# Three-tile blocks of the spline sums: matmuls of one sum first, those of the other behind them; VectorE's two steps placed apart

## The diff under test

TensorE adds a block's three tiles to `PU` at their places in the loop, as before. It no longer adds a tile to `PF` right behind that; once the block's third tile is in `PU`, it adds all three to `PF`, one after the other. The semaphore of the finished tile (`s_sum`, which ScalarE's squares count) goes up at the matmuls into `PF`. VectorE's `add_spline` becomes `add_line` (the product, from `PU`) and `add_level` (the addition, from `PF`), and some other VectorE work is put between the two: a clamp, the layer-2 statistics, half of the layer-1 statistics. `add_line(i, 2)` now comes ahead of `add_x1(i + 2, (3,))`, `back_stats` ahead of `clamp(i, 9)`, and `clamp(i + 1, 0)` ahead of `row_stats_end`. The numbers of operations on each engine stay the same.

```diff
--- before.py
+++ after.py
@@ -1635,19 +1635,19 @@
                     dve.tensor_tensor(part, block_bank("x1", i, b)[:, :].rearrange("q (g w o) -> q g w o", g=2, o=4), part,
                                       ALU.add).then_inc(s_x1, 1)
 
-            def normalise(i):
+            def normalise(i, half):
 
                 xi = XT[i % 3].rearrange("q (w h d) -> q d w h", h=H, d=PAIR)
-                for half in range(2):
-                    for b in (2 * half, 2 * half + 1):
-                        k, before, use = bank_of("turn", i, b)
-                        dve.wait_ge(free[k], before + 1)
-                    for d2 in range(PAIR):
-                        ins = dve.bn_stats(bn1[:, d2, half * 6:half * 6 + 6], xi[:, d2, half * 8:half * 8 + 8])
-                ins.then_inc(s_bn1, 1)
-                dve.wait_ge(s_bn1, i + 1)
-                parts = bn1[:].rearrange("q d (n s) -> q d n s", s=3)
-                dve.tensor_reduce(ms1[:], parts[:, :, :, 1], AX_X, ALU.add).then_inc(s_ms1, 1)
+                for b in (2 * half, 2 * half + 1):
+                    k, before, use = bank_of("turn", i, b)
+                    dve.wait_ge(free[k], before + 1)
+                for d2 in range(PAIR):
+                    ins = dve.bn_stats(bn1[:, d2, half * 6:half * 6 + 6], xi[:, d2, half * 8:half * 8 + 8])
+                if half == 1:
+                    ins.then_inc(s_bn1, 1)
+                    dve.wait_ge(s_bn1, i + 1)
+                    parts = bn1[:].rearrange("q d (n s) -> q d n s", s=3)
+                    dve.tensor_reduce(ms1[:], parts[:, :, :, 1], AX_X, ALU.add).then_inc(s_ms1, 1)
 
             def deviations(i):
 
@@ -1712,18 +1712,27 @@
                 dve.tensor_scalar(WK[n % 3].rearrange("q (w f) -> q w f", w=4), TT[:, :, b * 512:b * 512 + 512],
                                   low[:, g:g + 1], high[:, g:g + 1], ALU.max, ALU.min).then_inc(s_w, 1)
 
-            def add_spline(i, b):
+            def add_line(i, b):
 
                 p = i % 2
                 if b == 0:
                     dve.wait_ge(s_lines, 2 * i + 2)
                 xi = XT[i % 3][:, b * 512:b * 512 + 512].rearrange("q (w h d) -> q d w h", h=H, d=PAIR)
-                ui, fi = [t[:, :].rearrange("q (w h d) -> q d w h", h=H, d=PAIR) for t in (PU, PF)]
+                ui = PU[:, :].rearrange("q (w h d) -> q d w h", h=H, d=PAIR)
                 ub = UB[:].rearrange("q d (w h) -> q d w h", h=H)
+                if b or not first(i):
+                    dve.wait_ge(s_x2, 8 * i + 2 * b)
                 dve.wait_ge(s_sumu, 4 * i + b + 1)
                 for d2 in range(PAIR):
                     dve.scalar_tensor_tensor(ub[:, d2], ui[:, d2], slope[p][:, d2:d2 + 1], xi[:, d2], ALU.add,
                                              ALU.mult).then_inc(s_ub, 1)
+
+            def add_level(i, b):
+
+                p = i % 2
+                xi = XT[i % 3][:, b * 512:b * 512 + 512].rearrange("q (w h d) -> q d w h", h=H, d=PAIR)
+                fi = PF[:, :].rearrange("q (w h d) -> q d w h", h=H, d=PAIR)
+                ub = UB[:].rearrange("q d (w h) -> q d w h", h=H)
                 dve.wait_ge(s_sum, TILES * i + KG * b + KG)
                 for d2 in range(PAIR):
                     dve.wait_ge(s_ub, 8 * i + 2 * b + d2 + 1)
@@ -1749,7 +1758,8 @@
                 row_stats_start(dve, st, i, X3[i][:, :])
 
             add_x1(0, (0, 1, 2, 3))
-            normalise(0)
+            normalise(0, 0)
+            normalise(0, 1)
             deviations(0)
             variance1(0)
             scale_in(0)
@@ -1759,27 +1769,33 @@
 
             for i in range(OP):
                 if not first(i):
-                    add_spline(i - 1, 3)
+                    add_line(i - 1, 3)
                 if not last(i):
-                    normalise(i + 1)
+                    normalise(i + 1, 0)
+                if not first(i):
+                    add_level(i - 1, 3)
+                if not last(i):
+                    normalise(i + 1, 1)
                 if not first(i):
                     signs(i - 1)
                 if not last(i):
                     deviations(i + 1)
                 for n in (3, 4, 5):
                     clamp(i, n)
-                add_spline(i, 0)
+                add_line(i, 0)
                 if not last(i):
                     variance1(i + 1)
                 clamp(i, 6)
+                add_level(i, 0)
                 clamp(i, 7)
                 if not last(i):
                     scale_in(i + 1)
                 clamp(i, 8)
-                add_spline(i, 1)
-                clamp(i, 9)
+                add_line(i, 1)
                 if not first(i):
                     back_stats(i - 1)
+                clamp(i, 9)
+                add_level(i, 1)
                 if not end(i):
                     add_x1(i + 2, (0, 1))
                 clamp(i, 10)
@@ -1788,18 +1804,22 @@
                 clamp(i, 11)
                 if not first(i):
                     row_stats_middle(dve, st, i - 1)
+                add_line(i, 2)
                 if not end(i):
                     add_x1(i + 2, (3,))
-                add_spline(i, 2)
+                if not last(i):
+                    clamp(i + 1, 0)
                 if not first(i):
                     row_stats_end(dve, st, i - 1, (i - 1) % 2)
+                add_level(i, 2)
                 if not last(i):
-                    for n in range(3):
+                    for n in (1, 2):
                         clamp(i + 1, n)
                 if not first(i):
                     spectra(i - 1)
 
-            add_spline(OP - 1, 3)
+            add_line(OP - 1, 3)
+            add_level(OP - 1, 3)
             signs(OP - 1)
             back_stats(OP - 1)
             row_stats_middle(dve, st, OP - 1)
@@ -1938,7 +1958,7 @@
                                     start=(n == 0), stop=False, is_transpose=True, skip_group_check=True)
                 ins.then_inc(s_t, 1)
 
-            def add_up(i, n):
+            def add_u(i, n):
 
                 b, g = n // KG, n % KG
                 squared(pe, i, n)
@@ -1949,6 +1969,10 @@
                                     start=(g == 0), stop=(g == KG - 1), tile_position=(0, w4 * C))
                 if g == KG - 1:
                     ins.then_inc(s_sumu, 1)
+
+            def add_f(i, n):
+
+                b, g = n // KG, n % KG
                 if g == 0 and (n > 0 or not first(i)):
                     pe.wait_ge(s_x2, 8 * i + 2 * b)
                 for w4 in range(4):
@@ -2028,7 +2052,10 @@
             back0(2)
             for i in range(OP):
                 for n in range(TILES):
-                    add_up(i, n)
+                    add_u(i, n)
+                    if n % KG == KG - 1:
+                        for m in range(n - KG + 1, n + 1):
+                            add_f(i, m)
                     if n == 0 and not first(i):
                         mean2_tensor(i - 1)
                     if n == 0 and not end(i) and not first(i):
```

## The computation

```python
x = x + _L0_conv_ref(_gn(x), ...)                # low-frequency product in the 3-D spectrum
x = x + _L1_conv_ref(_gn(x), L1_conv_grid, L1_conv_W)
x = x + _L2_conv_ref(_gn(x), ...)                # 3x3 convolution of sign(x)
x = x + _L3_conv_ref(_gn(x), L3_conv_W)          # low-frequency product in the 2-D spectrum

def _L1_conv_ref(x, grid, W):
    bases = _spline_bases(x, grid, SPLINE_ORDER)  # order 3, 12 knots, 8 bases
    return jnp.einsum('...ck,ck->...c', bases, W)
```

## Where the time went without the edit

| | |
|---|---|
| median of 3 runs | 837.27 us (835.38 to 838.43) |
| the profiled execution | 838.03 us |
| its span | 836.2 us (slowest core; the cores lie from 822.3 to 836.2 us) |
| granted TensorE clock, mean of each core | 0.874 to 0.893 |
| busy over the whole span | PE 644.1, DVE 530.3, ACT 285.0, POOL 285.2 us |
| L1948, matmuls into PU, first and last start | 578.0 and 752.9 us |

### Its profile

How to read it: one execution, slowest core, us unless ns; L and a number is a source line. 1 busy time by engine, 2 the same in 40 slices (tenths; PEclk the granted TensorE clock), 3 DMA queues, 4 the chain that set the end, 5 groups by cost and what they waited for, 6 DMA issues and landing times.

```text
span 836.2 us, 20678 instructions; the slowest of 8 cores (822.3 to 836.2 us)
## 1 busy us (share of the span) xinstructions
PE 644.1 (77%) x8775; PEld 425.7 (51%) x8775; DVE 530.3 (63%) x1077; ACT 285.0 (34%) x474; POOL 285.2 (34%) x321
## 2 busy tenths in 40 slices
PE   9999998788556577666566665577899988999667
PEld 5787777666333244343344442263345343457666
DVE  4888887679453666564656575345989687734214
ACT  3555555531110111110111101023868576733111
POOL 6898886599996000000000000006312224010000
PEclk9999999999877878785888676676999999999998
DMA  8999999797999999999999999446564434534453
GB/s 272 321 336 334 333 337 340 248 315 242 314 346 330 334 344 343 341 340 318 344 342 339 341 341 332 138 130 180 133 164 102 127 88 127 160 116 103 103 161 145
DMA packets 46999, 211.29 MB, mean 253 GB/s; under 512 B 16488, under 2 KB 27080, under 8 KB 33468
## 3 DMA queue, kind: packets, MB, share of 16 engines
q1 hardware_dynamic: 39606, 199.83, 73.3%
q0 software_dynamic: 2528, 6.25, 2.7%
q10 hardware_dynamic: 4774, 3.89, 1.6%
HBM read 183.22 MB, written 9.44 MB: 230 GB/s over the span
## 4 chain that ended last, share of the span: by engine, by line
DMA 35%; PE 29%; DVE 9%; issue 6%; ACT 1%; SPq 1%; ACTq 0%; POOL 0%; DVEq 0%; POOLq 0%
DMA O_four<-in_L_conv_w 19%; DMA L_w<-in_L_conv_w 14%; PE B_pm L941 6%; PE C_pu L1948 5%; PE C_pf L1955 4%; PE L_pd L324 3%; PE C_pa L1857 2%; PE C_pb L1912 1%; DVE C_wk L1712 1%; PE C_pa L1897 1%; PE C_pa L2016 1%; DVE O_four L1712 1%; PE C_pa L1978 1%; DVE C_ub L1725 1%; PE C_pb L1842 1%
## 5 line engine op out<-in xcount | busy, mean ns | idle before, releaser
L844 DVE TENSOR_TENSOR B_cross<-B_pm,L_diag 128x1024 f32<-128x1024 f32 x63 | 77.1, 1224 | 125.9 <-PE B_pm L941 124.3
L725 POOL DMA_DIRECT2D K_im<-K_y_last x2 | 1.4, 680 | 274.0 <-ACT K_y_last L808 274.0
L849 DVE TENSOR_REDUCE B_r<-B_cross 128x128 f32<-128x1024 f32 x63 | 76.9, 1220 | 2.2
L941 PE MATMUL B_pm<-L_w,B_sz 128*32 128x256 f32 x608 | 50.3, 486 | 35.2 <-DMA L_w<-in_L_conv_w 33.9
L941 PE MATMUL B_pm<-L_w,L_shared 128*32 128x256 f32 x608 | 48.8, 477 | 35.5 <-DMA L_w<-in_L_conv_w 35.5
L614 PE MATMUL A_ph<-A_fh,L_once 128*64 128x68 f32 x1664 | 63.3, 225 | 7.6 <-POOL L_once L497 3.7
L614 PEld LDWEIGHTS A_ph<-A_fh,L_once 128*64 128x64 f32 x1664 | 57.9, 137 | 17.1 <-POOL L_once L497 6.0
L1563 ACT ACTIVATE C_square<-C_wk,K_shut 128x2048 f32<-128x2048 f32 x32 | 63.1, 1995 | 7.3 <-DVE C_wk L1712 7.3
L1948 PE MATMUL C_pu<-C_square,K_cb 128*32 128x512 f32 x384 | 55.5, 643 | 12.7 <-DVE C_ub L1725 11.2
L808 ACT ACTIVATE B_sz<-L_pd 32x256 f32<-32x256 f32 x64 | 23.9, 374 | 118.0 <-PE L_pd L324 116.6
L434 ACT ACTIVATE L_shared<-A_ph 128x340 f32<-128x340 f32 (+1 forms) x96 | 46.3, 483 | 39.7 <-PE A_ph L614 27.1
(11 more groups left out here) (229 smaller groups left out, 1273.1 us busy)
## 6 DMA issues: line engine op xcount, KB each, us to landing
L_w<-in_L_conv_w SPq DMA_DIRECT2D x34, 2048.0 KB, 27.7
O_four<-in_L_conv_w SPq DMA_DIRECT2D x22, 2048.0 KB, 27.7
L_once<-in_x SPq DMA_DIRECT2D x12, 1024.0 KB, 19.5
O_four<-in_x SPq DMA_DIRECT2D x10, 1024.0 KB, 19.2
L_w<-in_x SPq DMA_DIRECT2D x10, 1024.0 KB, 19.4
L_w<-in_L_conv_w SPq DMA_DIRECT2D x12, 512.0 KB, 19.6
C_copies<-C_xt SPq DMA_DIRECT2D x40, 128.0 KB, 4.0
O_four<-in_L_conv_w SPq DMA_DIRECT2D x8, 512.0 KB, 17.8
```

Of the source, the lines that this page charges most:

```text
L844: dve.tensor_tensor(cross[:], P_m[u % 2][:, :].rearrange("p (n b) -> p n b", b=8), l0.diag[:].unsqueeze(1).broadcast_to([128, 128, 8]), AL ...
L849: dve.tensor_reduce(R[t % 2][:, 2 * half:2 * half + 2].rearrange("p k s o -> p (k s o)"), cross[:], AX_X, ALU.add).then_inc(s_r, 1)
L941: ins = pe.matmul(P_m[u % 2][kg * 32:kg * 32 + 32, at:at + 256], SZ[kw % 2][:, 2 * half + k2, hh * 4 + kg, 2 * s:2 * s + 2] .rearrange("p ...
```

## On the chip

The edit cost 1.2% of the run time.

The changed kernel takes 848.49 us (844.63 to 850.96, 4 runs) where the kernel before takes 836.96 us: 1.0124 times as long, 95% interval 1.009 to 1.0159. The profiled execution took 844.63 us, its span is 842.4 us (cores 833.8 to 842.4).

The account below looks back on a forecast made before the run. TensorE was taken as nearest to a bound. About 4 us from the earlier clamp and 4 us from covered waits, less 3 us for later work, gave net 5 us faster, 832.3 us; range 827.5 to 839 us.

Parts of the forecast that it names:

- What bounds the stretch: From 578 to 755 us TensorE is nearest to a bound, 162.1 of 177 us busy; only its 15 us standing can be won.
- The waits for the product UB would go for the larger part: TensorE's 8 waits before a block's first matmul into PU, 11.2 us in all, would mostly go, covered by matmuls into PF.
- This would bring 4 us: Waits of TensorE for the product UB that the deferred PF matmuls cover would save 4 us.
- The strongest slower way: square buffers held too long, 842 us: Squares wait for later PF matmuls: ScalarE loses 0.6 us in each of 16 blocks, net 5 us lost; slower by over 0.5%: 0.14.
- The earlier clamp would bring 1.3 us in each of three pairs: A 1.32 us clamp runs in VectorE's 4.46 us idle before 658.12, bringing its chain forward; about 4 us over three pairs.
- less 3 us for what comes later: Cost of 3 us: last PU product ahead of layer 0's output addition, and block 3's addition later by half the statistics.

## Review

### Why the prediction was wrong

The forecast was 832.3 us, in a range from 827.5 to 839 us; measured were 848.49 us, slower than before by 1.24% (0.9 to 1.6%).

The main cause of the slower time is one swap in VectorE's order: the layer-2 statistics of the pair before (`back_stats`) were put ahead of the clamp of tile 9. VectorE then waits up to 2.9 us for ScalarE's last copy of the convolution and spends 3.6 us on statistics before it clamps tile 9; ScalarE's square of that tile comes late, the copies of layer 3's row transform stand behind the square, and TensorE waits 4.43 us for them in each of two pairs, 8.9 us in all. With that swap alone taken back the kernel took 841.81 us, 1.0039 of before (1.0015 to 1.0063) instead of 1.0124. With that swap alone made in the kernel before, it took 1.007 (1.0049 to 1.009).

- **What bounds the stretch.** TensorE was named, 162.1 of 177 us busy. That holds. The stage, the time from the first to the last start of the matmuls into PU (median of the cores), was 170.5 us before. In the three kernels that lost over 0.5% it is 6.6 to 9.9 us longer, and each of them shows the new wait on TensorE at 2.4 us or more.
- **The waits for the product UB would go for the larger part.** They did: 11.2 us became 4.1 us in the changed kernel, 4.2 us with TensorE's new matmul order and VectorE's old one.
- **This would bring 4 us.** It brought none. With the matmul order alone the kernel took 0.9991 of before (0.9961 to 1.0021), for a buffer of squares is now held until its block's third tile is in PU and its own matmuls into PF are done. ScalarE, which never waited for a matmul into PF before, waited 20.1 us, and its squares and copies came late. What TensorE waits for ScalarE within the stage rose from 1.5 to 8.7 us, as much as the waits for UB had fallen. With a fifth buffer beside the matmul order that was 5.7 us and the time was 0.9942 (0.9928 to 0.9956), and the fifth buffer in the kernel before gave 1.0 (0.9976 to 1.0023). So the size, some 5 us, was near, but it takes a buffer that the change doesn't have. The Trainium skill, "Perfetto Trace Analysis", section "Identifying Performance Opportunities", says of a gap that repeats on the engine that should be saturated that it can mean too few buffers. The pair of runs with and without the fifth buffer fits, with a difference: the 20.1 us stood on ScalarE and not on TensorE, the busiest engine.
- **The strongest slower way: square buffers held too long, 842 us.** The mechanism is real, by the 20.1 and 25.4 us of waits, and a buffer more is worth 0.49 percentage points with the matmul order alone, 0.37 in the changed kernel. But alone it only cancels the gain, and it is not the main part of the loss: the changed kernel with a fifth buffer still took 1.0087 (1.0053 to 1.0122), with waits for the copies of 4.17 and 2.57 us. It had been priced at 0.6 us in each of 16 blocks, 9.6 us; 0.49 points are 4.1 us.
- **The earlier clamp would bring 1.3 us in each of three pairs.** It did not. In the pair that the forecast showed, the clamp of 1.38 us did run ahead of the step of the row statistics that ends VectorE's long wait (a reduction, L130). But the addition of block 2, which had stood ahead of that step, now stands behind it. From that reduction to the product that TensorE waits for it was 16.3 us before and is 15.9 us now, so 0.4 us came of the 1.3. The forecast counted what moved forward and not what moved back.
- **The step that failed: "less 3 us for what comes later".** It counted the last product ahead of the addition to layer 0's output, where TensorE's wait did grow (1.73 to 2.57 us in one pair), and the later addition of block 3. It left out the third move, statistics ahead of clamp 9, although the diff shows it. Both operations are VectorE's and both had to be done; the step took a swap of two such for free. What the swap does is read on the engines behind: who waits for clamp 9, and what stands behind that in its order.
- **The clock.** No term stood for it, and it is about half of the loss. Before, the row transform's 64 matmuls took 2.08 us and the next 8 into PU 1.06 us; behind one gap of 4.43 us they took 3.68 and 1.94 us, 2.5 us more. On all 8 cores both gaps are followed by such slow matmuls, 3.14 to 3.69 us in place of 2.08. In the stretch shown here the granted clock was 0.68 on average, so part of the time at the lower of its two levels, 1.2 GHz of 2.4. The first row is of the changed kernel, the second of the kernel before (columns: stretch, its length, busy us of PE, PEld, DVE, ACT and POOL, granted clock, DMA share, GB/s), both of the stretch with the second half of the row transform:

```profile
690.60:699.00 8.40, 8.40 (x98) 4.82 (x98) 0.65 (x1) 2.34 (x3) 2.90 (x6) 0.68 0.71 200
```

```profile
688.50:697.00 8.50, 8.20 (x166) 5.03 (x162) 6.43 (x23) 6.37 (x7) 1.95 (x5) 1.00 0.43 104
```

The Trainium skill, "TensorE: Matmul & The Clock Gate", section "What's actually happening", describes the half rate as what the array falls to when it idles, and activity as what lifts it; these rows agree.

Where the 9.9 us of the stage went is read by splitting it into TensorE's busy and idle time. The matmuls are the same in all these kernels, so more busy time is slower matmuls; only the new matmul order puts 1.7 us of them behind the end of the stage. Medians of the 8 cores in one execution each, us:

| kernel | stage | busy | idle |
|---|---|---|---|
| before | 170.5 | 154.4 | 15.6 |
| as changed | 180.4 | 159.2 | 21.3 |
| as changed, clamp 9 ahead of the statistics again | 170.3 | 153.3 | 16.5 |
| before, with that swap alone | 177.1 | 158.7 | 18.9 |
| matmul order alone | 169.8 | 153.1 | 16.2 |
| matmul order and a fifth buffer | 166.9 | 154.4 | 13.3 |

As changed, idle time grew by 5.7 us and busy time by 4.8 us, or 6.5 with the 1.7 us of work that left the stage. The granted clock over the stage was 0.98 or 0.99 on six of the cores before and is 0.93 to 0.95 on all eight as changed. Most of both growths goes when the one swap is taken back. The profiled core before had itself a slow stretch in this stage (160.0 us busy at a granted clock of 0.94, where six of the other cores had 0.98 or 0.99 and under 156 us), so a comparison of the two slowest cores hides most of what the clock took.

What stays open: the 0.4% that remain with clamp 9 back in place. The stage then seems as long as before (170.3 and 170.5 us), but with the 1.7 us of work that left it, it is 1.5 us longer, and 1.7 us is also what two executions at the same kernel time differed by. VectorE's other new places are suspected by the difference to the matmul order alone, and not shown.

### What to carry to other kernels

When work is reordered on an engine that has idle time, follow each swap outward: list what the delayed operation releases, and what stands behind that in the next engine's fixed order. Here a late clamp reached TensorE through its square and through a copy that needed neither clamp nor square and only stood behind them. When a group of matmuls is deferred, count how many tiles its input buffers must now live and try a buffer more with it; the same order gave 0.999 of before without and 0.994 with one more. And when the bounding engine's stage grows, split it into busy and idle time: here the same matmuls were busy for longer at a lower granted clock, and the waits alone explained too little.

### What the runs showed of the hardware

TensorE's clock fell after short gaps in a dense stretch. With the swap alone made in the kernel before, it stood for 2.38 us and the granted clock was 0.70 over the 5.7 us behind that (5.64 of them busy), against 1.00 in the gap itself (columns as in the stretches above):

```profile
692.00:694.30 2.30, 0.00 (x0) 0.00 (x0) 2.23 (x2) 2.30 (x3) 0.00 (x0) 1.00 0.06 14
694.30:700.00 5.70, 5.64 (x82) 3.23 (x82) 0.00 (x0) 5.24 (x6) 2.89 (x6) 0.70 0.77 216
```

The place repeats twice on each of 8 cores, ahead of the same 64 matmuls, so the kernels can be compared there:

| gap, us | kernel | the 64 matmuls took longer than 2.09 us in |
|---|---|---|
| 4.43 | as changed | 16 of 16 (3.14 to 3.69) |
| 2.38 | before, with the swap alone | 12 of 16 (2.63 to 3.59) |
| 1.07 | as changed, clamp 9 put back | 0 of 16 |

In the middle row the four exceptions are two cores, whose granted clock stayed at 1.00 behind both gaps. So the same gap can cost a core its clock or not, and where it does the wait costs more than its own length: 2.5 us on top of 4.43 us in the one pair that was added up.
